# Slot attention on one core: small scalings moved out of VectorE's list, sigmoids computed through tanh

### What does this kernel compute?

```python
def step(carry, xs):                       # for each time step
    Sk, Sv = carry
    gt = jnp.exp(g_t)                      # exp(logsigmoid): the kernel uses sigmoid(f)
    bw = b_t[:, :, None] * w_t             # beta times the normed, silu'd w
    Sk = Sk * gt[:, :, None, :] + k_t[..., :, None] * bw[:, :, None, :]
    Sv = Sv * gt[..., None] + bw[..., None] * v_t[:, :, None, :]
    s = jnp.einsum('bhd,bhdm->bhm', q_t, Sk) * SCALE
    a = jax.nn.softmax(s, axis=-1)
    o_t = jnp.einsum('bhm,bhmd->bhd', a, Sv)
...
# q, k, v, w: a convolution over 4 steps, then silu; w divided by its L2 norm (eps 1e-6)
# o: rms norm (eps 1e-5) times norm_w, times sigmoid(gate + bg2); then @ Wo, added to x
```

### What was edited?

The maximum of the logits is taken negated by the reduction itself, and SCALE is applied to the key-query block instead, through a second vector `csa`/`csb` that GpSimd computes. The squared denominators are multiplied by 1e-5, and 1e-6 is added to the sums of squares, on GpSimd. Each sigmoid becomes a tanh of half the argument: for the decays a second ScalarE pass applies 0.5 x + 0.5; for the output gate VectorE's multiplication adds 1 in place of the factor `norm_w`, and half of `norm_w` is multiplied into the output weights on GpSimd once per head. The order of the lists stays as it was. Half a is shown; half b has the same edits.

```diff
# VectorE
-                        nc.vector.reduce_max(mxa[:, :], tiles(PS[3][:, :]), AX.X).then_inc(softmax_a_by_dve, 1)
-                        dve.wait_ge(softmax_a_by_dve, m * 2 + 1)
-                        nc.vector.tensor_scalar(nmxa[:, :], mxa[:, :], -SCALE, None, ALU.mult).then_inc(softmax_a_by_dve, 1)
+                        nc.vector.reduce_max(nmxa[:, :], tiles(PS[3][:, :]), AX.X, negate=True).then_inc(softmax_a_by_dve, 1)
...
-                        nc.vector.scalar_tensor_tensor(SGa[:, :], SGa[:, :], NW[:, 0:1], PS[2][:, :], ALU.mult, ALU.mult).then_inc(onorm_a_by_dve, 1)
+                        nc.vector.scalar_tensor_tensor(SGa[:, :], SGa[:, :], 1.0, PS[2][:, :], ALU.add, ALU.mult).then_inc(onorm_a_by_dve, 1)
...
-                        dve.wait_ge(onorm_a_by_pool, m * 2 + 1)
-                        nc.vector.tensor_scalar(den2a[:, :], den2a[:, :], 1e-5, None, ALU.mult).then_inc(onorm_a_by_dve, 1)
...
-                        dve.wait_ge(wnorm_a_by_act, n * 1 + 1)
-                        nc.vector.tensor_scalar(ssa[:, :], ssa[:, :], 1e-6, None, ALU.add).then_inc(wnorm_a_by_dve, 1)
# ScalarE
-                            last = nc.scalar.activation(tile(CAa[:, :], j), tile(PS[3], j), ACT.Exp, bias=nmxa[:, j:j + 1], scale=SCALE, accum_out=dena[:, j:j + 1])
+                            last = nc.scalar.activation(tile(CAa[:, :], j), tile(PS[3], j), ACT.Exp, bias=nmxa[:, j:j + 1], accum_out=dena[:, j:j + 1])
...
-                        nc.scalar.activation(GWVa[:, 0:512], PS[3][:, :], ACT.Sigmoid).then_inc(sigmoid_a_by_act, 1)
+                        nc.scalar.activation(GWVa[:, 0:512], PS[3][:, :], ACT.Tanh, scale=0.5).then_inc(tanh_a_by_act, 1)
+                        act.wait_ge(tanh_a_by_act, n + 1)
+                        nc.scalar.activation(GWVa[:, 0:512], GWVa[:, 0:512], ACT.Copy, scale=0.5, bias=0.5).then_inc(sigmoid_a_by_act, 1)
...
-                        nc.scalar.activation(SGa[:, :], PS[2][:, :], ACT.Sigmoid, bias=BG[:, at(hq)]).then_inc(sigmoid_a_by_act, 1)
+                        nc.scalar.activation(SGa[:, :], PS[2][:, :], ACT.Tanh, bias=BG[:, at(hq)], scale=0.5).then_inc(sigmoid_a_by_act, 1)
...
-                            last = nc.scalar.activation(tile(CAa[:, :], j), tile(PS[0], j), ACT.Copy, scale=c4a[:, j:j + 1])
+                            last = nc.scalar.activation(tile(CAa[:, :], j), tile(PS[0], j), ACT.Copy, scale=csa[:, j:j + 1])
# GpSimd
                         nc.gpsimd.tensor_tensor(den2a[:, :], dena[:, :], dena[:, :], ALU.mult).then_inc(onorm_a_by_pool, 1)
+                        pool.wait_ge(onorm_a_by_pool, m * 3 + 1)
+                        nc.gpsimd.tensor_tensor(den2a[:, :], den2a[:, :], EPSO[:, :], ALU.mult).then_inc(onorm_a_by_pool, 1)
...
+                        if gq == 0:
+                            pool.wait_ge(out_weights_dma, hq * 16 + 16)
+                            nc.gpsimd.tensor_tensor(WO[:, :], WO[:, :], NW[:, 0:1].to_broadcast([128, 256]), ALU.mult).then_inc(out_weights_by_pool, 1)
...
-                        pool.wait_ge(wnorm_a_by_dve, n * 1 + 1)
+                        pool.wait_ge(wnorm_a_by_act, n * 1 + 1)
+                        nc.gpsimd.tensor_tensor(ssa[:, :], ssa[:, :], EPSW[:, :], ALU.add).then_inc(wnorm_a_by_pool, 1)
+                        pool.wait_ge(wnorm_a_by_pool, n * 4 + 1)
                         nc.gpsimd.tensor_tensor(ssa[:, :], ssa[:, :], NEGHALF[:, :], ALU.pow).then_inc(wnorm_a_by_pool, 1)
-                        pool.wait_ge(wnorm_a_by_pool, n * 2 + 1)
+                        pool.wait_ge(wnorm_a_by_pool, n * 4 + 2)
                         nc.gpsimd.tensor_tensor(c4a[:, :], ssa[:, :], BETA2[:, tiles_of(h, gp * 8 + 0)], ALU.mult).then_inc(wnorm_a_by_pool, 1)
+                        pool.wait_ge(wnorm_a_by_pool, n * 4 + 3)
+                        nc.gpsimd.tensor_tensor(csa[:, :], c4a[:, :], SCALES[:, :], ALU.mult).then_inc(wnorm_a_by_pool, 1)
# TensorE
                         if gq == 0:
-                            pe.wait_ge(out_weights_dma, hq * 16 + 16)
+                            pe.wait_ge(out_weights_by_pool, hq + 1)
```

More of the change, by code:

```diff
@@ L800, in gsa @@
         NEGHALF = sb("neghalf", [128, 4])
+        EPSO, EPSW, SCALES = sb("epso", [128, 4]), sb("epsw", [128, 4]), sb("scales", [128, 4])
         BETA2 = BETA[:, :, :].rearrange("p h i -> p (h i)")
@@ L816, in gsa @@
         c4a, c4b = sb("c4a", [128, 4]), sb("c4b", [128, 4])
-        mxa, mxb = sb("mxa", [128, 4]), sb("mxb", [128, 4])
+        csa, csb = sb("csa", [128, 4]), sb("csb", [128, 4])
         nmxa, nmxb = sb("nmxa", [128, 4]), sb("nmxb", [128, 4])
@@ L946, in gsa @@
         out_weights_dma = signal("out_weights_dma")
+        out_weights_by_pool = signal("out_weights_by_pool")
+        halved_by_pool = signal("halved_by_pool")
         passed_by_dve = signal("passed_by_dve")
@@ L989, in gsa @@
         residual_b_by_dve = signal("residual_b_by_dve")
+        tanh_a_by_act = signal("tanh_a_by_act")
         sigmoid_a_by_act = signal("sigmoid_a_by_act")
+        tanh_b_by_act = signal("tanh_b_by_act")
         sigmoid_b_by_act = signal("sigmoid_b_by_act")
@@ L1016, in gsa @@
         wnorm_a_by_act = signal("wnorm_a_by_act")
-        wnorm_a_by_dve = signal("wnorm_a_by_dve")
         wnorm_a_by_pool = signal("wnorm_a_by_pool")
         wnorm_b_by_act = signal("wnorm_b_by_act")
-        wnorm_b_by_dve = signal("wnorm_b_by_dve")
         wnorm_b_by_pool = signal("wnorm_b_by_pool")
@@ L1154, in pair @@
                     if earlier:
-                        pe.wait_ge(onorm_b_by_dve, l * 3 + 1)
+                        pe.wait_ge(onorm_b_by_dve, l * 2 + 1)
                         for j in range(4):
@@ L1301, in pair @@
                         if gq == 0:
-                            pe.wait_ge(out_weights_dma, hq * 16 + 16)
-                        pe.wait_ge(onorm_a_by_dve, m * 3 + 1)
+                            pe.wait_ge(out_weights_by_pool, hq + 1)
+                        pe.wait_ge(onorm_a_by_dve, m * 2 + 1)
                         for j in range(4):
@@ L1362, in pair @@
                     gr = (gp - 2) % 4
-                    if earlier:
-                        dve.wait_ge(softmax_b_by_dve, l * 2 + 1)
-                        nc.vector.tensor_scalar(nmxb[:, :], mxb[:, :], -SCALE, None, ALU.mult).then_inc(softmax_b_by_dve, 1)
                     if before:
@@ L1442, in pair @@
                         dve.wait_ge(onorm_b_by_act, l * 1 + 1)
-                        nc.vector.scalar_tensor_tensor(SGb[:, :], SGb[:, :], NW[:, 0:1], PS[6][:, :], ALU.mult, ALU.mult).then_inc(onorm_b_by_dve, 1)
+                        nc.vector.scalar_tensor_tensor(SGb[:, :], SGb[:, :], 1.0, PS[6][:, :], ALU.add, ALU.mult).then_inc(onorm_b_by_dve, 1)
                     if before:
@@ L1448, in pair @@
                         nc.vector.tensor_tensor(TMPa[:, 1, :], PS[1][:, 0:256], Ga[:, 3, :], ALU.mult).then_inc(level_a_by_dve, 1)
-                    if earlier:
-                        dve.wait_ge(onorm_b_by_pool, l * 2 + 1)
-                        nc.vector.tensor_scalar(den2b[:, :], den2b[:, :], 1e-5, None, ALU.mult).then_inc(onorm_b_by_dve, 1)
                     if within:
@@ L1459, in pair @@
                         dve.wait_ge(read_b_by_pe, l * 2 + 2)
-                        dve.wait_ge(onorm_b_by_dve, l * 3 + 2)
+                        dve.wait_ge(onorm_b_by_pool, l * 3 + 2)
                         nc.vector.scalar_tensor_tensor(r0b[:, :], PS[4][:, 0:4], 1.0 / 128, den2b[:, :], ALU.mult, ALU.add).then_inc(onorm_b_by_dve, 1)
@@ L1466, in pair @@
                         nc.vector.tensor_tensor(late(GWVb[:, 0:1024], 1), late(GWVb[:, 0:1024], 1), late_ends(GWVb[:, 0:1024], 1), ALU.mult).then_inc(decay_b_by_dve, 1)
-                        dve.wait_ge(wnorm_b_by_act, m * 1 + 1)
-                        nc.vector.tensor_scalar(ssb[:, :], ssb[:, :], 1e-6, None, ALU.add).then_inc(wnorm_b_by_dve, 1)
                     if within:
@@ L1489, in pair @@
                         dve.wait_ge(output_b_by_pe, l * 1 + 1)
-                        dve.wait_ge(onorm_b_by_pool, l * 2 + 2)
+                        dve.wait_ge(onorm_b_by_pool, l * 3 + 3)
                         for j in range(4):
@@ L1591, in pair @@
                         dve.wait_ge(read_a_by_pe, m * 2 + 2)
-                        dve.wait_ge(onorm_a_by_dve, m * 3 + 2)
+                        dve.wait_ge(onorm_a_by_pool, m * 3 + 2)
                         nc.vector.scalar_tensor_tensor(r0a[:, :], PS[0][:, 0:4], 1.0 / 128, den2a[:, :], ALU.mult, ALU.add).then_inc(onorm_a_by_dve, 1)
@@ L1620, in pair @@
                         dve.wait_ge(output_a_by_pe, m * 1 + 1)
-                        dve.wait_ge(onorm_a_by_pool, m * 2 + 2)
+                        dve.wait_ge(onorm_a_by_pool, m * 3 + 3)
                         for j in range(4):
@@ L1626, in pair @@
                         dve.wait_ge(softmax_b_by_pe, m * 2 + 1)
```

(58 more changed lines are left out.)

### What does the profiler show before the change?

How to read it: one execution, slowest core, us unless ns; L and a number is a source line. 1 busy time by engine, 2 the same in 40 slices (tenths; PEclk the granted TensorE clock), 3 DMA queues, 4 the chain that set the end, 5 groups by cost and what they waited for, 6 DMA issues and landing times. The chain is left out here.

```text
span 5121.6 us, 113480 instructions
## 1 busy us (share of the span) xinstructions
PE 4927.6 (96%) x37926; PEld 3636.5 (71%) x37926; DVE 4230.1 (83%) x10048; ACT 3733.4 (73%) x9700; POOL 2307.0 (45%) x2976
## 2 busy tenths in 40 slices
PE   7999999999999999999999997979999989989899
PEld 4777777777777777777777776868756667778666
DVE  4999999999999999999999995869722378868423
ACT  4999999999999999999999995748713444446233
POOL 2555555555556565655555553741133200011332
PEclk9999999999999999999999998989999999999999
DMA  5500000000000000000000001010012471010225
GB/s 170 173 3 8 6 3 8 7 2 8 7 3 7 7 4 6 8 6 3 8 6 3 8 1 33 17 35 2 24 73 90 135 248 61 2 47 22 87 96 164
DMA packets 178268, 204.34 MB, mean 40 GB/s; under 512 B 28683, under 2 KB 165772, under 8 KB 177040
## 3 DMA queue, kind: packets, MB, share of 16 engines
q1 hardware_dynamic: 161840, 159.07, 10.2%
q0 software_dynamic: 12960, 34.63, 1.8%
q10 hardware_dynamic: 2880, 3.10, 0.2%
HBM read 157.95 MB, written 114.16 MB: 53 GB/s over the span
## 5 line engine op out<-in xcount | busy, mean ns | idle before, releaser
L471 ACT ACTIVATE sl<-PSA 128x512 f32<-128x512 f32 x58 | 34.6, 597 | 253.6 <-PE PSA L172 249.0
L1900 POOL TENSOR_TENSOR gsa_qkb<-gsa_qkb,gsa_tmpb 128x256 f32<-128x256 f32 x64 | 47.7, 745 | 316.3 <-DVE gsa_tmpb L1555 316.3
L1863 POOL TENSOR_TENSOR gsa_qka<-gsa_qka,gsa_tmpa 128x256 f32<-128x256 f32 x64 | 47.6, 744 | 312.1 <-DVE gsa_tmpa L1422 312.1
L274 DVE TENSOR_TENSOR hidden<-sl,PSA 128x512 f32<-128x512 f32 x60 | 41.2, 686 | 173.9 <-ACT sl L471 164.8
L1857 POOL TENSOR_TENSOR gsa_qkb<-IDENT,gsa_dcolb 128x512 f32<-128x512 f32 x64 | 66.5, 1039 | 187.4 <-DVE gsa_dcolb L1379 187.4
L1895 POOL TENSOR_TENSOR gsa_qka<-IDENT,gsa_dcola 128x512 f32<-128x512 f32 x64 | 66.5, 1040 | 184.3 <-DVE gsa_dcola L1517 184.3
L1111 PE MATMUL PSA<-XT,gsa_wa 128*128 128x512 f32 x256 | 123.2, 604 | 9.8 <-DMA gsa_wa<-in_w_heads 7.9
L415 DVE COPY ffn0b_hT<-PSA 128x256 f32<-128x256 f32 x71 | 30.2, 425 | 122.8 <-PE PSA L213 121.1
L415 DVE COPY ffn1b_hT<-PSA 128x256 f32<-128x256 f32 x71 | 30.1, 425 | 121.3 <-PE PSA L213 119.6
L548 POOL DMA_INDIRECT results<-ffn1b_Y,ffn1b_XI x71 | 69.8, 983 | 119.6 <-ACT ffn1b_Y L494 115.6
L548 POOL DMA_INDIRECT results<-ffn0b_Y,ffn0b_XI x71 | 69.5, 979 | 118.6 <-ACT ffn0b_Y L494 113.0
(11 more groups left out here) (853 smaller groups left out, 19369.6 us busy)
## 6 DMA issues: line engine op xcount, KB each, us to landing
pairs<-in_blank SPq DMA_DIRECT2D x2, 35904.0 KB, 128.9
ffn0b_XS<-pairs SPq DMA_DIRECT2D x71, 132.0 KB
ffn1b_XS<-pairs SPq DMA_DIRECT2D x71, 132.0 KB
gsa_wa<-in_w_heads SPq DMA_DIRECT2D x64, 128.0 KB, 2.1
X<-in_x SPq DMA_DIRECT2D x8, 512.0 KB, 8.0
mlstm_CX<-in_ctx SPq DMA_DIRECT2D x32, 128.0 KB, 2.1
ffn0b_WGU<-results SPq DMA_DIRECT2D x8, 512.0 KB, 5.2
ffn0b_WD<-results SPq DMA_DIRECT2D x8, 512.0 KB, 6.0
```

### How long did it take before?

| | before |
|---|---|
| median of 3 executions | 5095.83 us (5094.69 to 5101.16) |
| span of the profiled execution | 5121.6 us |
| PE busy | 4927.6 us (96%) |
| DVE busy | 4230.1 us (83%) |
| ACT busy | 3733.4 us (73%) |
| POOL busy | 2307.0 us (45%) |

### What did the forecast say?

The prediction took VectorE's list to set the pace, TensorE close behind. It counted 2.0 us per pair kept, 129 us, less some 5 for the output weights: 4972 us, 8 times in 10 between 4935 and 5040.

### What happened to the run time?

New time over old: 0.9855, so faster.

| | before | after |
|---|---|---|
| median | 5096.96 us (5094.69 to 5101.16, 4 runs) | 5026.35 us (5021.97 to 5027.52, 4 runs) |
| ratio | | 0.9855, 95% interval 0.9841 to 0.9869 |
| span of the profiled execution | 5121.6 us | 5025.0 us |

The change saves 70.6 us. The forecast was 4972 us, a saving of 124, within 4935 to 5040. Direction and range held; the saving is 57% of the forecast one.

A forecast was written before the change was run, and what follows sets the result against it.

The forecast's parts named there:

- VectorE's list sets the pace: Slot-attention stage: VectorE, busy 46.35 of 46.59 us per pair, sets the pace, with TensorE close behind at 46.49.
- six operations off the list give 2.2 us per pair: VectorE's list: scaled maximum 0.58 us, squared denominators 0.41 and added constant 0.1 go, 1.09 per half, 140 us at most.
- TensorE's starts leave it about 2.5 us per pair to give ... I count 2.0 us per pair kept: TensorE holds the pair at 44.0 us or above, VectorE at 44.4; 2.0 us per pair kept, 129 us.
- ScalarE's saving lies off the path: ScalarE: one 1.28 us table load fewer per half, a copy of about 0.60 added; some 1.2 us per pair freer.
- the wait for the scaled output weights costs about 1 us sixteen times, 5 us of it kept: Output weights, scaled on GpSimd per head just before use, may hold TensorE about 1 us sixteen times; some 5 us deducted.
- The rival, tanh in tables of its own: ScalarE keeps three loads per half plus the copy, GpSimd delays key-query scaling; pair up 0.5 us, about 5128; slower: 0.06.

### Why was the prediction right in direction and its saving three quarters too large?

The change saved 70.6 us where 124 were forecast (4972 us forecast, 5026.35 measured). The main cause: in each half of a pair, VectorE's list could run ahead by only some 0.7 us before it met exps that were not ready yet, although 1.07 us of work had been taken out of it there.

- **Forecast: VectorE's list sets the pace, since it is busy 46.35 of 46.59 us and stands in no longer wait.** True in one stretch only. The busy share could not tell. In the kernel before, cutting the last tap of the query's convolution (1 us per pair off VectorE) brought 0.12 us per pair, ratio 0.9981, and the same cut at the key's tap brought nothing (ratio 0.9999). Half a matmul more per half, 0.86 us of TensorE per pair, cost nothing beside the gate's matmul (5097.49 us) but 0.72 us per pair among the projections (5150.91 us). The pair is a loop through several engines. As the traces show it before: TensorE's dense stretch to the masked matmul (L1128, L1275), VectorE from its product (L1446, L1581) to the sum of the exps (L1517, L1379), two GpSimd operations of 1.04 and 0.93 us that hold VectorE's next products, VectorE to its first copy (L1534, L1396), and TensorE again. Measured between VectorE's operations, one half is 11.62 us from the product to the sum of the exps, 3.80 to the first copy and 7.87 back to the product. With the change these are 10.94, 3.82 and 7.86: only the first became shorter, and all the operations that the change removes had stood in it. That they stood there was luck as far as the forecast goes, for it gave no reason that told this stretch from the others; the same amount taken out elsewhere brought next to nothing.

- **Forecast: six operations off the list give 2.2 us per pair.** As a size of VectorE's work right: 46.35 became 44.08 us. Taken alone, with the sigmoids left as they were, they brought 1.41 us per pair (46.74 to 45.33) and the lowest median, 5014.78 us, ratio 0.9832.

- **The step that failed: "TensorE's starts leave it about 2.5 us per pair to give ... I count 2.0 us per pair kept".** Measured 1.15 by the mean of all pairs, and 1.36, twice 0.68, by the three plain pairs of each head's four. The room was read from TensorE's total, for which the forecast showed no row, and not from the path that runs beside VectorE's stretch. That path is TensorE to the key's projection, a ScalarE copy of 0.69 us that starts 0.04 us after the modelled end of the last matmul, the table load of 1.28 and the exps. Before, the exps waited 0.31 us for the scaled maximum, and after they ended VectorE was still 0.34 us from using them: 0.65 us per half in all, 1.3 per pair. After the change the exps follow their table load in 0.01 us and VectorE uses them 0.03 us after they end, in both halves of all 64 pairs. The rest of the 1.07 us went two ways. The product next to the removed scaling is now held by the GpSimd operation that used to hold the scaling: it takes 0.61 us (median) in one half and 0.72 in the other where it took 0.41. And 0.1 to 0.16 us is VectorE waiting for the exps. That this path now sets the stretch is read from the traces; no run shortened ScalarE's copy or load there.

- **Forecast: ScalarE's saving lies off the path.** Right. The load of 1.28 us is gone and ScalarE is busy 1.5 us per pair less, yet with sigmoids and load put back the plain pairs have the same stretches (10.94, 3.82 and 7.86 us), and the median is no higher (5014.78 us). The load that went stood ahead of the decays; the one that now counts stands ahead of exp and stayed.

- **Forecast: the wait for the scaled output weights costs about 1 us sixteen times, 5 us of it kept.** The wait was right, its weight too small: in one of each head's four pairs the stretch that holds it takes 12.08 us instead of 10.94, 1.14 us sixteen times, 18 us, so all of it is kept. With the multiplication some 11 us earlier in GpSimd's list that stretch is 10.94 again and the pair 0.16 us shorter, 10 us over the stage (5019.55 us by the median). The sum, put right with both terms, is 64 pairs of 1.36 us less 18: 69 us, against 70.6 measured.

- **The rival, tanh in tables of its own, didn't come about:** none of the stage's 254 table loads stands ahead of a tanh; before there were 384, 128 of them ahead of a sigmoid.

### What carries over to other kernels?

A list without gaps is not a bottleneck along its whole length. Before counting an operation's time as gained, take its stretch: from the last operation that needed a tile of TensorE, ScalarE or GpSimd to the next one that does. Ask how long that next tile lies ready before it is read, and how much of its own lateness the removed operation had caused. The sum of the two, here 0.34 and 0.31 us per half, caps the gain, whatever is removed, until the path of that tile is shortened too. A cheap test is to put the same small piece of work at two places of a list: here 0.86 us of TensorE cost 0 at one and 0.72 at the other.

### What did the runs show of the hardware that was not expected?

Some of VectorE's operations whose operands all lie in SBUF last until a running GpSimd operation ends, even on four columns. The scaling of the maximum on 128x4, over 64 executions of the kernel before (shortest, median, longest in ns), and the added constant on the same shape:

```profile
L1365 DVE TENSOR_SCALAR gsa_nmxb<-gsa_mxb x64: 170/674/758, 144.5 to 3088.0; 128x4 f32<-128x4 f32 x64
```

```profile
L1468 DVE TENSOR_SCALAR gsa_ssb<-gsa_ssb x64: 150/157/170, 115.6 to 3060.4; 128x4 f32<-128x4 f32 x64
```

The first needs 170 ns at best and takes 674 as a rule. At 1523.77 to 1524.44 its twin in half a (L1499) lies over this operation of GpSimd, which ends at 1524.42:

```profile
1523.68 0.74 POOL L1893 TENSOR_TENSOR gsa_aab<-gsa_cab,gsa_masks 128x256 f32<-128x256 f32 x1
```

In every pair between 230 and 3000 us both scalings of the maximum and both of the denominators end 0.02 to 0.03 us after the GpSimd operation beside them. So most of what the change took off VectorE was such waiting. It can move, too: with the scaling gone the in-place products next to it take 722 and 614 ns by the median (L1371, L1501) where they took 408 and 409, and end 0.28 us after the same GpSimd operation, while L1434 fell from a median of 818 ns to 302. Not every GpSimd operation does this: the added constant L1468 runs beside GpSimd's power of a 128x4 tile (L1878, 1517.27 to 1518.41) in its 157 ns. Nor is every VectorE operation held: in the kernel with the key's tap cut, L1528, both inputs in SBUF, takes 0.94 us beside GpSimd's L1897, where the same product L1529 takes 0.41 with no GpSimd operation beside it, while L1525, with one input in PSUM, takes 0.42 us beside L1895. The scaling of the maximum has one SBUF input and is held all the same, 674 ns by the median. Beside the power of a 128x4 tile the in-place product L1466, both inputs in SBUF, takes its usual 0.40 us while L1878 runs, and L1878 reads SBUF too. What tells the operations that are held from those that are not, these runs don't show.
